# A mixing layer with 64 experts on one core: one slice and half of the logit scaling on ScalarE, the token comparison and two clears moved

## The diff under test

In the first stage the eighth slice of each group is normalised by ScalarE, at the head of its step for the group, and no more by VectorE; ScalarE's sigmoid of a and b takes the product of three groups back, not two. In the second stage ScalarE scales the logits on even steps (eight operations of 128x64), VectorE on odd ones. In the tail the comparison of the chosen tokens stands, on VectorE and TensorE, behind the first expert layer, and GpSimd clears two buffers before it waits for the cells to gather.

```diff
@@ -611,6 +611,10 @@
             G.affine_select(out=before, in_=before, compare_op=ALU.is_gt, fill=0.0,
                             base=0, pattern=[[1, P]], channel_multiplier=-1).then_inc(tail_pool, 1)
 
+            G.memset(hidden4, 0.0).then_inc(cleared, 1)
+            for v in range(NX):
+                pool.wait_ge(y_stored[v], NG // NX * 16)
+            G.memset(pooled1, 0.0).then_inc(cleared, 1)
             pool.wait_ge(cell_ready, 1)
             for k in range(K):
                 pool.indirect_dma_start(out=place_got[:, k:k + 1], out_offset=None, in_=place_cells,
@@ -622,8 +626,6 @@
                 pool.indirect_dma_start(out=rows[:, k], out_offset=None, in_=out_rows,
                                         in_offset=bass.IndirectOffsetOnAxis(ap=tok_u[:, k:k + 1], axis=0)
                                         ).then_inc(rows_in, 16)
-            G.memset(pooled1, 0.0).then_inc(cleared, 1)
-            G.memset(hidden4, 0.0).then_inc(cleared, 1)
 
             pool.wait_ge(final_ready, 1)
             for k in range(K // 2):
@@ -644,9 +646,19 @@
             act.dma_start(w_z_dram, w_z_made).then_inc(w_z_parked, 16)
 
 
+            def normalise(v, pairs):
+
+                act.wait_ge(norm_ready, pairs)
+                act.sem_inc(act_gate, 1)
+                at = v % 2 * GT + GT - 1
+                A.activation(x_in[:, v % NX1, GT - 1], x_in[:, v % NX1, GT - 1], ACT.Identity,
+                             scale=norm1[:, v // 2 % 2, 0, at:at + 1], bias=norm1[:, v // 2 % 2, 1, at:at + 1]).then_inc(xn_own, 1)
+
             def body1(r):
                 for u in range(U1):
                     n = r * U1 + u
+                    if valid(n):
+                        normalise(u, r * (U1 // 2) + u // 2 + 1)
                     for half in range(2):
                         m, v = n - 1, (u - 1) % U1
                         if valid(m):
@@ -668,10 +680,10 @@
                             act.wait_ge(xt_psum, 2 * n + half + 1)
                             since(act, proj_ready, 2 * (n - 1) + half + 1)
                             A.activation(xT1[:, half], psum[:, half, :], ACT.Copy, bias=1.0).then_inc(xt_ready, 1)
-                    m, v = n - 2, (u - 2) % U1
+                    m, v = n - 3, (u - 3) % U1
                     if valid(m):
                         act.wait_ge(prod_ready, m + 1)
-                        rm = chunk_of(r, u, 2)
+                        rm = chunk_of(r, u, 3)
                         act.wait_ge(at_psum, 4 * rm + 4)
                         act.sem_inc(act_gate, 1)
                         blk, g = group_at(m)
@@ -714,6 +726,18 @@
                         for i in range(E // GS):
                             e = (r - h * (GS // U2)) * (U2 * E // GS) + u * (E // GS) + i
                             act.dma_start(w_sb[:, e], weight1[e, 0:CZ, :]).then_inc(w1_in, 16)
+                    k, w = n - 3, (u - 3) % U2
+                    if u % 2 == 0 and valid(k):
+                        act.wait_ge(l_psum, k + 1)
+                        act.wait_ge(lt_psum, k)
+                        act.sem_inc(act_gate, 1)
+                        act.wait_ge(chain2, (r * (U2 // 2) + (u - 3) // 2 + 1) * CH2)
+                        act.sem_inc(act_gate, 1)
+                        for t in range(GT):
+                            at = w % 2 * GT + t
+                            last = A.activation(logit[:, t], psum[:, 4 + w % 2, t * E:(t + 1) * E], ACT.Copy,
+                                                scale=yroot[:, w // 2 % 2, at:at + 1])
+                        last.then_inc(logit_ready, 1)
                     k = n - 1
                     if valid(k):
                         act.wait_ge(y_psum, n)
@@ -891,13 +915,6 @@
                     stats(7)
                     if even:
                         chain(11)
-                    m, v = n - 3, u - 3
-                    if valid(m):
-                        dve.wait_ge(norm_ready, (r * (U1 // 2) + v // 2) + 1)
-                        V.tensor_scalar(x_in[:, v % NX1, GT - 1], x_in[:, v % NX1, GT - 1],
-                                        norm1[:, v // 2 % 2, 0, v % 2 * GT + GT - 1:v % 2 * GT + GT],
-                                        norm1[:, v // 2 % 2, 1, v % 2 * GT + GT - 1:v % 2 * GT + GT],
-                                        ALU.mult, ALU.add).then_inc(xn_own, 1)
                     if even:
                         chain(12)
                     rm, w = chunk_of(r, u, 5), (u - 5) % U1
@@ -952,11 +969,14 @@
             for zi in range(C, NPRE):
                 take_z(zi, 1, zi % C, 7 - zi % 2)
 
-            def root2_op(i, par, base):
+            def root2_op(i, par, base, groups=0):
 
                 st = st2[:, par]
                 if i > 1:
                     dve.wait_ge(chain2, base + i)
+                    dve.sem_inc(dve_gate, 1)
+                if i == 5:
+                    since(dve, logit_ready, groups)
                     dve.sem_inc(dve_gate, 1)
                 if i < 4:
                     spread_op(i, st, tmp2, EPS_T).then_inc(chain2, 1)
@@ -975,7 +995,7 @@
                     def chain(*ops):
                         if chains:
                             for i in ops:
-                                root2_op(i, cpar, cbase)
+                                root2_op(i, cpar, cbase, 2 * p - 2)
 
                     def chain_last():
 
@@ -1016,7 +1036,7 @@
                         dve.sem_inc(dve_gate, 1)
                         V.max_index(out=place[:, b, s], in_max=cand[:, b, s, 0:K], in_values=psum[:, 6, :]).then_inc(cand_done, 1)
                     k, w = n - 3, (u - 3) % U2
-                    if valid(k):
+                    if u % 2 == 1 and valid(k):
                         dve.wait_ge(l_psum, k + 1)
                         since(dve, lt_psum, k)
                         dve.sem_inc(dve_gate, 1)
@@ -1200,20 +1220,6 @@
             V.tensor_copy(tok_u, got[:, 0])
             V.drain().then_inc(tok_ready, 1)
 
-            for k in range(K // 2):
-                V.tensor_scalar(diag[:, k], ident[:, :], got[:, 0, k:k + 1], None, ALU.mult)
-            V.drain().then_inc(diag_ready, 1)
-            dve.wait_ge(tok_row_psum, 1)
-            V.tensor_copy(tok_row, psum[:, 0, :].rearrange("p (k q) -> p k q", q=P))
-            V.drain()
-            for s in range(K // 2):
-                for t in range(K // 2):
-                    V.tensor_scalar(same[:, s, t], tok_row[:, t], got[:, 0, s:s + 1], None, ALU.is_equal)
-            V.drain()
-            for t in range(K // 2):
-                V.tensor_tensor(same_before[:, t], same[:, t, t], before, ALU.mult)
-            V.drain().then_inc(same_ready, 1)
-
             dve.wait_ge(rows_in, 16 * K // 2)
             for k in range(K // 2):
                 V.bn_stats(st3[:, k], rows[:, k])
@@ -1232,12 +1238,6 @@
             V.tensor_copy(pooled1[:, :, bass.ds(0, 32, 33)], psum[:, 1, 0:E].rearrange("p (j e) -> p j e", j=2))
             V.drain().then_inc(pooled_ready, 1)
 
-            dve.wait_ge(count_psum, 1)
-            V.tensor_scalar(tok_wf, psum[:, 5, 0:K // 2], 1.0, float(2 * N * N), ALU.min, ALU.mult)
-            V.drain()
-            V.tensor_tensor(tok_wf, tok_wf, got[:, 0], ALU.add)
-            V.drain()
-            V.tensor_copy(tok_w, tok_wf)
             dve.wait_ge(h1_done, EC)
             dve.wait_ge(last_in, 64)
             V.tensor_tensor(hpre, w1_last, psum[:, 3, :], ALU.add)
@@ -1257,6 +1257,26 @@
                 V.tensor_copy(hidden4[:, :, :, bass.ds(16 * 33 * half, 16, 33)],
                               ht[:, :, half, :, 16 * half:16 * (half + 1)])
             V.drain().then_inc(ht_ready, 1)
+            for k in range(K // 2):
+                V.tensor_scalar(diag[:, k], ident[:, :], got[:, 0, k:k + 1], None, ALU.mult)
+            V.drain().then_inc(diag_ready, 1)
+            dve.wait_ge(tok_row_psum, 1)
+            V.tensor_copy(tok_row, psum[:, 0, :].rearrange("p (k q) -> p k q", q=P))
+            V.drain()
+            for s in range(K // 2):
+                for t in range(K // 2):
+                    V.tensor_scalar(same[:, s, t], tok_row[:, t], got[:, 0, s:s + 1], None, ALU.is_equal)
+            V.drain()
+            for t in range(K // 2):
+                V.tensor_tensor(same_before[:, t], same[:, t, t], before, ALU.mult)
+            V.drain().then_inc(same_ready, 1)
+
+            dve.wait_ge(count_psum, 1)
+            V.tensor_scalar(tok_wf, psum[:, 5, 0:K // 2], 1.0, float(2 * N * N), ALU.min, ALU.mult)
+            V.drain()
+            V.tensor_tensor(tok_wf, tok_wf, got[:, 0], ALU.add)
+            V.drain()
+            V.tensor_copy(tok_w, tok_wf)
             dve.wait_ge(o_psum, 1)
             V.tensor_copy(o_sb, psum[:, 4, 0:CZ])
             V.drain().then_inc(ot_ready, 1)
@@ -1412,19 +1432,6 @@
 
             pe.drain()
             pe.sem_inc(ends, 1)
-            pe.wait_ge(diag_ready, 1)
-            pe.wait_ge(tail_pool, 5)
```

(24 more changed lines are left out.)

## What the kernel has to compute

```python
def conv(x):            # x = layernorm(input) over channels
    a = sigmoid((x @ Wa1 + ba1) * (x @ Wa2 + ba2))
    b = sigmoid((x @ Wb1 + bb1) * (x @ Wb2 + bb2))
    g = sigmoid(x @ Wg + bg)
    z = einsum('bikc,bkjc->bijc', a, b)
    return g * (ln(z, ln2_g, ln2_b) @ Wz + bz)

def ffn(x):             # x = layernorm(tokens), one sequence of 512*512 tokens
    probs = softmax(einsum('bsd,ed->bse', x, gate_w) + gate_b, axis=1)   # over tokens
    topv, topi = top 8 tokens of each expert
    pooled = einsum('bked,bke->bed', x[topi], topv)
    h = gelu([pooled, 1] @ weight1[e])
    o = [h, 1] @ weight2[e]
    outputs = zeros.at[topi].add(o * topv)       # tokens chosen by several experts add up

y = x + conv(layernorm(x));  out = y + ffn(layernorm(y))
```

## Where the time went without the edit

| what | value |
|---|---|
| time, median of 3 executions | 2914.31 us (2913.3 to 2914.92) |
| the profiled execution's own time | 2909.01 us, span 2907.3 us |
| busy over the span | TensorE 2459.2 us (85%), VectorE 2511.9 (86%), ScalarE 1338.0 (46%), GpSimd 1836.7 (63%) |
| first stage, 60 to 1120 us (1060 us) | TensorE 965.54, VectorE 945.49, ScalarE 754.65, GpSimd 847.72; transfers 84% of the DMA engines, 268 GB/s |
| second stage, 1250 to 2700 us (1450 us) | TensorE 1255.19, VectorE 1336.46, ScalarE 501.79, GpSimd 835.92; transfers 81%, 277 GB/s |
| 2700 to 2740 us (end of the second stage) | transfers 99%, 365 GB/s |
| granted TensorE clock, mean | 0.953 |

### Its profile

The page is one execution under the profiler, slowest core; times in us unless marked ns, Lnnn a source line. Parts: engine busy times, 40 slices in busy tenths (PEclk is TensorE's granted clock), DMA queues, the critical chain, the costliest instruction groups (busy, mean ns, idle before and its releaser), DMA issues. The chain is left out here.

```text
span 2907.3 us, 73777 instructions
## 1 busy us (share of the span) xinstructions
PE 2459.2 (85%) x16595; PEld 2059.6 (71%) x16595; DVE 2511.9 (86%) x9891; ACT 1338.0 (46%) x3008; POOL 1836.7 (63%) x2714
## 2 busy tenths in 40 slices
PE   5999999999999977888888888888888888877716
PEld 4888888888888865776767766666767777666514
DVE  6999999999999952999899998899999999999950
ACT  3877777777777751333333333333333333333300
POOL 5988888888888854665566655555556656555420
PEclk9999999999999988999999999999999999899957
DMA  5988888888888854887778877778878878799806
GB/s 169 286 278 279 275 276 276 274 279 277 274 280 278 276 205 132 292 291 264 271 272 271 283 269 253 256 262 275 276 262 282 283 267 283 253 328 335 301 25 236
DMA packets 276382, 763.57 MB, mean 263 GB/s; under 512 B 45594, under 2 KB 78812, under 8 KB 275932
## 3 DMA queue, kind: packets, MB, share of 16 engines
q1 hardware_dynamic: 246988, 740.20, 75.8%
q10 hardware_dynamic: 28560, 19.35, 2.3%
q0 software_dynamic: 512, 0.53, 0.1%
HBM read 472.00 MB, written 287.97 MB: 261 GB/s over the span
## 5 line engine op out<-in xcount | busy, mean ns | idle before, releaser
L523 POOL TENSOR_SCALAR arena<-arena 128x128 f32<-128x128 f32 x1792 | 859.7, 493 | 198.1 <-DVE arena L826 198.1
L1307 PE MATMUL psum<-w_all,arena 128*128 128x192 f32 x4096 | 910.2, 328 | 0.1
L589 POOL TENSOR_TENSOR arena<-arena 128x512 f32<-128x512 f32 x256 | 326.1, 1274 | 614.3 <-DVE arena L997 405.9
L721 ACT ACTIVATE arena<-psum 128x1024 f32<-128x1024 f32 x256 | 262.0, 1023 | 856.2 <-PE psum L1378 846.5
L1307 PEld LDWEIGHTS psum<-w_all,arena 128*128 128x128 f32 x4096 | 627.8, 194 | 39.2 <-ACT arena L670 0.4
L1304 PE MATMUL psum<-ident,arena 128*128 128x128 f32 x2048 | 566.8, 277 | 80.3 <-ACT arena L670 57.7
L1032 DVE BATCH_NORM_STATS2 arena<-arena 128x6 f32<-128x128 f32 x2048 | 504.4, 282 | 31.8 <-POOL arena L591 27.6
L853 DVE BATCH_NORM_STATS2 arena<-arena 128x6 f32<-128x128 f32 x2048 | 506.5, 279 | 0.4 <-issue 0.3
L1378 PE MATMUL psum<-w_exp,arena 128*128 128x64 f32 x4096 | 501.1, 277 | 0.0
L1378 PEld LDWEIGHTS psum<-w_exp,arena 128*128 128x128 f32 x4096 | 495.0, 198 | 0.0
L1304 PEld LDWEIGHTS psum<-ident,arena 128*128 128x128 f32 x2048 | 288.6, 141 | 132.3 <-issue 122.0
(11 more groups left out here) (186 smaller groups left out, 3273.9 us busy)
## 6 DMA issues: line engine op xcount, KB each, us to landing
arena<-in_x_dram SPq DMA_DIRECT2D x512, 512.0 KB, 5.0
gate_dram<-arena SPq DMA_DIRECT2D x256, 512.0 KB, 5.3
arena<-gate_dram SPq DMA_DIRECT2D x256, 512.0 KB, 5.8
out_dram<-arena SPq DMA_DIRECT2D x256, 512.0 KB, 3.2
arena<-aT_dram SPq DMA_DIRECT2D x128, 256.0 KB, 5.3
aT_dram<-arena SPq DMA_DIRECT2D x64, 256.0 KB, 2.6
b_flat<-in_L_ffn_weight_dram ACTq DMA_DIRECT2D x64, 256.0 KB, 5.5
b_flat<-in_L_ffn_weight_dram SPq DMA_DIRECT2D x32, 512.0 KB, 11.0
```

What stands on the lines that cost most here:

```text
L523: norm = G.tensor_scalar(x_in[:, s, t], x_in[:, s, t], norm1[:, par, 0, i + t:i + t + 1], norm1[:, par, 1, i + t:i + t + 1], ALU.mult, ALU ...
L589: G.tensor_tensor(yg[:, s, 0:HT], yg[:, s, 0:HT], xg[:, s, 0:HT], ALU.add)
L1307: pr = PE.matmul(psum[:, 2 + 2 * half + t // 2, at:at + 4 * C + CZ], xT1[:, half, t * P:(t + 1) * P], w_all[:, :], start=True, stop=True)
```

## On the chip

Change in run time: +3.6%.

The changed kernel takes 3018.48 us (median of 4 executions, 3013.68 to 3031.44), the kernel before 2913.81 us in the same comparison: 1.0362 times as long, 95% interval 1.0331 to 1.0393, or 104.7 us slower. The profiled execution of the changed kernel took 3031.44 us, at the upper end of its four.

A forecast was written before the change was run, and what follows sets the result against it. The prediction took VectorE to bound the second stage and TensorE alone to need about 3.7 us a group in the first; 2914 - 28 (first stage) - 58 (second) - 9 (tail) = 2819 us, range 2762 to 2864.

The forecast's parts named there:

- about 3.95 us a group ... 28 us gained: First stage: a group falls from about 4.06 us to 3.95, not TensorE's 3.7; 256 x 0.11 = 28 us gained.
- the ring: First stage: ScalarE's new operation, perhaps 0.3 us, stands just before TensorE needs the slice, behind two copies, a gate and L678.
- The change takes 0.39 us from VectorE: First stage: VectorE loses 0.39 us of work a group, and L678 can take an older product.
- Half of the 256 go to ScalarE ... I count 58: Second stage, VectorE-bound: half the logit scalings (L1026, 0.67 us each) move to idle ScalarE; 86 us at most, 58 counted.
- 9 us gained: Tail: the comparison (10.23 us and more) hides under weight transfers; earlier clears may delay VectorE's search a little; 9 us gained.
- The way to the other side: First stage: ScalarE's in-order queue delivers the last slice late every group, 4.5 us a group; 2960 us, chance of slower 0.07.

## Looking back

### Why the prediction was wrong

The forecast was 2819 us (2762 to 2864), with a chance of 0.07 for slower; measured were 3018.48 us against 2913.81.

**Main cause, not foreseen at all: ScalarE's first loop was fetched anew at every turn.** The normalisation on ScalarE brought its loop from 300 to 340 instructions and moved its start, as counted in the built programs (ScalarE's branches in the traces are as far apart). In the changed kernel ScalarE then stood still about 4 us once in each 16 groups (43.7 us in 11 turns), at the end of a turn, with four more instruction packets a turn (121 instead of 76 between 200 and 1000 us). In the one gap that was looked at closely TensorE stood idle 4.6 us with it, and its granted clock was 0.51 for the next 6 us. With 33 instructions that do nothing put ahead of the loop the packets fell to 73, the gap went, and the kernel took 2954.32 us; with 66 of them it took 3021.29 us with the gaps; with the loop shortened to 308 instructions in its old place, by leaving out waits, 2946.49 us. So the refetch, with the slowed TensorE behind it, costs 64 to 72 us of the 104.7. The rule behind it is an inference from six placements. The loops that stayed free of gaps (300 and 308 instructions from 377 on, 340 from 472, 348 from 473) and those that did not (340 from 439 and from 505) are told apart if a packet of 8192 bytes holds 128 instructions, ScalarE keeps three such blocks, and the blocks begin 52 to 72 instructions before the count does. How many blocks it keeps was not measured by itself.

The Trainium skill, Runtime: NRT & Kernel Launch, section Instruction fetch mechanics, says that a taken branch to code outside the two pages held waits for a fetch; the trace agrees that there is such a wait, of 4.16 us in one gap. It gives pages of 16 KiB, 256 instructions; the packets on this queue have 8192 bytes, and no position of two pages of 256 instructions tells the placements above apart, so the measurement decides.

**Step "about 3.95 us a group ... 28 us gained" in the first stage.** The prediction took VectorE's work off a step of 4.06 us, added a little for ScalarE's order, and expected 3.95. (Its 197 groups are 198 in the row it names, one of them at the edge; other rows count 197, and 4.06 is right.) It was 4.55 us, and the stage costs 102.5 us: the changed kernel with its first stage restored (the slice back on VectorE, the sigmoid two groups back) took 2915.99 us. Behind the refetch stand two mis-sized terms. The new operation was put at 0.3 us and took 0.50. And it stands in a ring that the prediction named and priced too low: TensorE's second half of a group, then four operations and the new one on ScalarE, then TensorE's next second half, 4.12 us. With the slice normalised half a group earlier, where ScalarE is idle, the kernel with the shortened loop went from 2946.49 to 2925.74 us: 20.8 us for the order.

**Step "The change takes 0.39 us from VectorE".** Duration is not what an operation's removal gives back. VectorE was busy 3.81 us a group before (749.87 us in 197 groups) and 3.69 us with the shortened loop and the earlier slice (712.21 in 193): 0.12 us. And it stood idle where it had not: the removed operation had been the work between two results that depend on each other, and without it VectorE waited 22.1 us in 800 for its own result at that place. So the some 10 us that are left of the first stage's loss (2925.74 against 2915.99) have this likely reason; no run isolated it.

**Step "Half of the 256 go to ScalarE ... I count 58" in the second stage.** The prediction took VectorE for the bound and counted two thirds of the 86 us that the moved scalings last. With the first stage restored the kernel equalled the one before (1.0002, 0.9985 to 1.0019), with 10 us gained in the tail, so the second stage gained nothing and lost perhaps 8. VectorE was indeed busy 92% of it, and its work fell by 59 us (1471.96 to 1412.76). But what VectorE waited for in the stage went up at once. The wait of its statistics for GpSimd's addition of x, in the kernel before, from 1170 to 2770 us:

```profile
DVE arena L1032 <- POOL arena L591: 20.8, 44, 1.4
```

and the same wait in the kernel after, 1286 to 2902 us, with one for TensorE's products:

```profile
DVE arena L1052 <- POOL arena L591: 67.3, 112, 1.5
DVE b_flat L942 <- PE psum L1356: 19.8, 13, 4.7
```

On even steps the scaling had run while GpSimd added x (two operations of 1.27 us); without it VectorE reaches the statistics early and waits. 46.5 us of the saving are found again in this one line. That this wait is the whole reason was not tried on the chip. Fetched code does not explain it: between 1500 and 2500 us there are 64 instruction packets before, 63 after, and 76 with the first stage restored, and the two changed kernels take about the same for the stage (1692.4 and 1687.4 us, 1676.3 before).

**Step "9 us gained" in the tail.** Right in size, 126.9 us instead of 137.1, and the statistics of the gathered rows indeed no longer stand behind the comparison. But the price was read off a row that seems to have been long for another reason. The comparison's 16 operations took 12.38 us in the kernel before: five of them 10.23 us while GpSimd ran its two clears, the last ten 1.96. In the kernel after, with no clear beside them, all 16 took 3.23 us. The change moved both the comparison and the clears, so moving the clears alone might have brought most of the 9 us. The two were not tried apart, and the right number is in part luck. That the comparison hides under the weight transfers holds: its last product ends at 2992.0 us, and the transfers run until about 3010. The search was delayed a little by the clears, as said: the addition ahead of it took 4.57 us instead of 1.28.

**The way to the other side** was named, "ScalarE's in-order queue delivers the last slice late in every group, 4.5 us a group", at 2960 us and 0.07. The step came out at 4.55, but that is luck: lateness in every group made up 21 us, and most of it was one long gap in 16 groups. The chance was too low in any case: the ring could have been added up from the trace of the kernel before (four operations of ScalarE, the sigmoid among them, and the new one, against half of TensorE's step), and no gain that is bounded by another engine's order should have been counted at two thirds.

### What to carry to other kernels

Adding instructions to a loop on one engine can cost more than the work they do: look for a gap of some microseconds once in each turn, and for more instruction packets in the same stretch, before believing the releaser that the profile names for it; a few idle instructions ahead of the loop are a cheap test. Before a move is priced by a long row, look whether another engine's work beside it made the row long. Time taken off the busiest engine comes back only where nothing else ends just then: look which wait would stand in the place of the removed operation. A slice handed to another engine belongs in that engine's idle time, not at the end of the chain that the receiver waits for.

### What the runs showed of the hardware that was not expected

- A kernel whose ScalarE loop has the same 340 instructions took 2954.32 us with 33 idle instructions ahead of the loop and 3021.29 us with 66; the granted clock from 200 to 1000 us went from 0.97 with the gaps to 1.00 without.
- One pause of 4.6 us on TensorE was followed by about 6 us at a granted clock of 0.51, so that a gap of 4 us on another engine held TensorE back for longer than the gap itself.
- A ScalarE operation of 128x128 with a scale and a bias for each row, from and to on-chip memory, took 0.50 us, more than its copy of 128x256 out of the accumulators (0.38 us).
- Sixteen VectorE operations of 128x128 took 12.38 us while GpSimd cleared two buffers, and 3.23 us with no clear beside them.
